# Edge-row fetches of a graph layer: 18 chunks moved to ScalarE's DMA queue, the shares of SP and Pool reset

### What is the reference?

```python
h = jnp.maximum(_layernorm(x, axis=-1), 0.0)
hx = jnp.einsum('ni,rio->rno', h, weight)
msg = hx[edge_type, src]
agg = jax.ops.segment_sum(msg, dst, num_segments=num_nodes)
out = x + agg * 0.5 ** 0.5 + h_bias + (h @ loop_weight) * 0.5 ** 0.5
```

### What does the change do?

SP's list becomes 36 chunks (three in every eight steps). A second list of 18 chunks, the fifth chunk (k = 4) of every fifth step from step 8 on, goes to ScalarE, which fetches 26 (or 25) rows of one such chunk at the end of each of its first 90 turns, into 2 buffers of their own. Pool's buffers become 15. The list's addresses are awaited by ScalarE before its first turn.

```diff
-    NB = 17
+    NB = 15
     SB = 3
+    AB = 2
...
     SYNC_K = K // 2
-    SYNC_STEPS = [range(4, STEPS - 1, 5), range(6, STEPS - 1, 5)]
+    SYNC_STEPS = [range(3, STEPS - 1, 8), range(6, STEPS - 1, 8), range(8, STEPS - 1, 8)]
+    SCALAR_K = 4
+    SCALAR_STEPS = range(8, STEPS - 1, 5)
+    SCALAR_ROWS = [(0, 26), (26, 52), (52, 77), (77, 103), (103, 128)]
...
-        rows = sb("rows", [P, NB + SB, 2 * D], fp16)
+        rows = sb("rows", [P, NB + SB + AB, 2 * D], fp16)
...
+            def fetch_rows(t):
+                j, (a, b) = t // len(SCALAR_ROWS), SCALAR_ROWS[t % len(SCALAR_ROWS)]
+                if a == 0 and j >= AB:
+                    act.wait_ge(summed, scalar_chunks[j - AB] + 1)
+                q = listed.index(scalar_chunks[j])
+                _, start = nc.values_load_multi_w_load_instructions(
+                    row_offsets[q:q + 1, a:b], engines=[mybir.EngineType.Activation],
...
+                for p in range(a, b):
+                    act.dma_start(rows[p:p + 1, NB + SB + j % AB, :].bitcast(mybir.dt.uint8),
+                                  table_bytes[:, bass.ds(start[p - a], ROW_BYTES)]).then_inc(scalar_landed[j % AB], 16)
...
+                act.wait_ge(list_ready, 1)
                 for t in range(TILES - 2):
                     stage_tile(t)
                     copy_hT(t)
...
                     if raw_step(t + 2) is not None:
                         scale_raw(raw_step(t + 2))
+                    if t < len(SCALAR_ROWS) * len(scalar_chunks):
+                        fetch_rows(t)
...
+                        elif c in scalar_chunks:
+                            j = scalar_chunks.index(c)
+                            pe.wait_ge(scalar_landed[j % AB], 16 * P * (j // AB + 1))
+                            now = rows[:, NB + SB + j % AB, :]
```

More of the change, by code:

```diff
@@ L72, in relational_graph_layer @@
     list_ranges = [(K * steps[0] + SYNC_K, K * steps.step, len(steps)) for steps in SYNC_STEPS]
+    scalar_chunks = [K * s + SCALAR_K for s in SCALAR_STEPS]
+    list_ranges.append((K * SCALAR_STEPS[0] + SCALAR_K, K * SCALAR_STEPS.step, len(SCALAR_STEPS)))
     listed = [a + d * i for a, d, n in list_ranges for i in range(n)]
@@ L210, in relational_graph_layer @@
         sync_landed = [sem(f"sync_rows_landed{b}") for b in range(SB)]
+        scalar_landed = [sem(f"scalar_rows_landed{b}") for b in range(AB)]
         list_split = sem("listed_sources_split")
@@ L504, in store_tile @@
                 act.dma_start(out[t * P:t * P + n, :], result[0:n, t % 2, :]).then_inc(stored[t % 2], 16)
+            def fetch_rows(t):
[5 more added lines that the diff above has]
+                    row_offsets[q:q + 1, a:b], engines=[mybir.EngineType.Activation],
+                    min_val=0, max_val=(N - 1) * ROW_BYTES,
+                    skip_runtime_bounds_check_because="the sources of edges are nodes")
+                for p in range(a, b):
+                    act.dma_start(rows[p:p + 1, NB + SB + j % AB, :].bitcast(mybir.dt.uint8),
+                                  table_bytes[:, bass.ds(start[p - a], ROW_BYTES)]).then_inc(scalar_landed[j % AB], 16)
             def copy_hT(t, to=own_hT):
```

### What did one profiled run look like?

How to read it: one execution, slowest core, us unless ns; L and a number is a source line. 1 busy time by engine, 2 the same in 40 slices (tenths; PEclk the granted TensorE clock), 3 DMA queues, 4 the chain that set the end, 5 groups by cost and what they waited for, 6 DMA issues and landing times.

```text
span 2084.1 us, 40498 instructions
## 1 busy us (share of the span) xinstructions
PE 1542.8 (74%) x10568; PEld 1190.6 (57%) x10568; DVE 1321.9 (63%) x4144; ACT 529.2 (25%) x525; POOL 1546.1 (74%) x1631
## 2 busy tenths in 40 slices
PE   0027788788888778788788788787788787778777
PEld 0015566666666666566566566565566565666556
DVE  7755666666666666666766666766756665756552
ACT  5731321321321321321312312312312222312120
POOL 7777777777777777777777777777777777777772
PEclk9999888888898898888988888889888898888898
DMA  9964444444444444444444444444444444444441
GB/s 357 336 220 121 130 124 131 131 124 131 131 124 131 131 122 132 130 124 131 132 123 131 131 124 131 131 124 131 131 124 131 125 130 130 123 129 131 118 131 53
DMA packets 137080, 290.37 MB, mean 139 GB/s; under 512 B 36190, under 2 KB 80986, under 8 KB 133774
## 3 DMA queue, kind: packets, MB, share of 16 engines
q0 software_dynamic: 77904, 212.83, 35.2%
q10 hardware_dynamic: 44034, 51.22, 7.2%
q1 hardware_dynamic: 14908, 23.71, 3.5%
HBM read 262.02 MB, written 25.60 MB: 138 GB/s over the span
## 4 chain that ended last, share of the span: by engine, by line
POOL 34%; PE 21%; issue 15%; SPq 15%; DMA 13%; DVE 1%; ACT 1%; DVEq 0%; POOLq 0%; ACTq 0%
POOL rows L391 33%; PE psum L892 13%; SPq L317 12%; DMA rows<-h_table,src_i 8%; PE psum L957 5%; DMA h_table<-room 4%; SPq L312 3%; PE psum L897 1%; PE psum L885 1%; DMA rows<-h_table 1%; DMA room<-x 1%; PE psum L943 1%; ACT psum L457 1%; DVE room L758 0%; DVE stats L582 0%
## 5 line engine op out<-in xcount | busy, mean ns | idle before, releaser
L391 POOL DMA_INDIRECT rows<-h_table,src_i x1527 | 1451.4, 950 | 472.7 <-issue 431.1
L758 DVE TENSOR_TENSOR room<-room,psum 128x256 f32 x1661 | 696.4, 419 | 635.8 <-PE psum L957 552.0
L892 PE MATMUL psum<-w_sb,room 128*128 128x256 f32 x3072 | 1028.2, 454 | 11.0 <-DVE result L722 11.0
L957 PE MATMUL psum<-onehot,rows 128*128 128x128 f16 x6260 | 666.6, 237 | 407.6 <-DMA rows<-h_table,src_i 344.3
L957 PEld LDWEIGHTS psum<-onehot,rows 128*128 128x128 f16 x6260 | 478.5, 106 | 698.6 <-DMA rows<-h_table,src_i 458.1
L892 PEld LDWEIGHTS psum<-w_sb,room 128*128 128x128 f32 x3072 | 607.4, 225 | 64.5 <-ACT room L484 8.6
L484 ACT COPY room<-room 128x2048 f32<-128x2048 f32 x96 | 182.3, 1898 | 1328.4 <-DVE room L758 1277.0
L697 DVE TENSOR_SCALAR onehot<-lane,base_i 128x128 f16<-128x128 f16 x1565 | 428.4, 275 | 64.4 <-DVE room L758 0.5
L486 ACT COPY room<-zeros 128x2048 f32<-128x2048 f32 x96 | 182.3, 1899 | 3.1
L897 PE MATMUL psum<-w_sb,own_hT 128*128 128x256 f32 x384 | 121.4, 399 | 0.0
L380 POOL DMA_INDIRECT raw<-x,src_i x96 | 93.7, 976 | 31.3 <-issue 29.0
(11 more groups left out here) (55 smaller groups left out, 304.0 us busy)
## 6 DMA issues: line engine op xcount, KB each, us to landing
rows<-h_table SPq DMA_DIRECT2D x4864, 1.0 KB
rows<-h_table,src_i POOLq DMA_INDIRECT x1527
own<-h_table ACTq DMA_DIRECT2D x97, 128.0 KB
own_x<-x ACTq DMA_DIRECT2D x97, 128.0 KB
out<-result ACTq DMA_DIRECT2D x97, 128.0 KB
room<-x SPq DMA_DIRECT2D x12, 1024.0 KB, 7.2
h_table<-room ACTq DMA_DIRECT2D x12, 1024.0 KB, 7.3
w_sb<-weight SPq DMA_DIRECT2D x2, 1024.0 KB
```

What stands on the lines that cost most here:

```text
L391: nc.gpsimd.indirect_dma_start(out=rows[:, q % NB, :], out_offset=None, in_=table[:, :], in_offset=bass.IndirectOffsetOnAxis(ap=src_i[:, c ...
L758: nc.vector.tensor_tensor(window, window, sum_of(c).rearrange("p (a w) -> p a w", w=W), ALU.add).then_inc(added, 1)
L892: nc.tensor.matmul(ps_out[:, 0:D], stage[:, m, :], w_sb[:, h, r, :], start=(m == 0), stop=False)
L957: last = nc.tensor.matmul(sum_of(c)[:, h * P:(h + 1) * P], now[:, part * D + h * P:part * D + (h + 1) * P], onehot[:, k, :], start=(part = ...
```

### How fast was the old version?

| what | value |
| --- | --- |
| median of 3 runs | 2087.11 us (2086.81 to 2088.41) |
| profiled execution | 2085.94 us, span 2084.1 us |
| granted TensorE clock, mean | 0.875 of full speed |
| PE busy | 1542.8 us (74%) |
| POOL busy | 1546.1 us (74%) |
| DVE busy | 1321.9 us (63%) |
| ACT busy | 529.2 us (25%) |
| share of the chain that ended last | POOL 34%, PE 21%, issue 15%, SPq 15%, DMA 13% |

### Did it help?

The kernel now needs 1.8% less time.

The changed kernel takes 2049.52 us (median of 4 runs, 2048.95 to 2051.0) against 2086.96 us for the kernel before in the same comparison: a ratio of 0.9822, 95% interval 0.9805 to 0.9839, or some 37 us less. The forecast was 2068 us, 2055 to 2094.

What follows compares the result with a forecast made beforehand. The prediction took Pool's gathers to set the end, with SP level: 2087 us, less 20 for fewer gathers, less 9 for stalls gone, plus 10 for held-up staging, gave 2068 us, range 2055 to 2094.

Steps and rivals of the forecast that it cites:

- Pool's gathers set the end; late SP rows are absorbed: Pool's gathers run almost gapless to 2049.9 us; late SP rows cost TensorE 58.7 us, nearly all absorbed by the buffers.
- 9 us for Pool's waits: With SP's chunk due about every 51.5 us, which 50.2 us just meets, most stalls go: up to some 9 us gained.
- 16 gathers at 1.254 us, 20 us: On Pool, 54 listed chunks instead of 38 leave 1,511 gathers, 16 fewer at 1.254 us each: 20 us less.
- 10 us for eleven held-up staging copies: ScalarE's fetch delays staging in eleven turns, TensorE waits about 4.6 us each, 51 us; Pool's lookahead absorbs most, 10 us charged.
- a row dearer on ScalarE: At 0.6 us per row, 26 rows overflow ScalarE's gap by 1.6 us in 90 turns: 2211 us; slower had chance 0.19.
- SP's 0.39 us for a row: On ScalarE, a fetched row was priced as on SP, 0.39 us, so 26 rows take 10.2 us.
- the 14 us it had read: In an ordinary turn ScalarE is free from 1018.5 us to the next staging near 1032.6, so 26 rows fit.

### Why was the prediction off?

**The cause.** Before the change the kernel ended when SP's row fetches did. SP issued 38 chunks of 128 rows back to back at 50.2 us each, from 132.4 to 2038.5 us; its list was spaced so that a chunk was due every 2.5 of the kernel's 98 steps, at Pool's own pace 2.5 x 1,527 / 98 x 1.253 = 48.8 us, so it lost over 1 us with each chunk, until from 1438 us on its rows came too late. In the last 584 us the chain that ended last ran through SP's queue for 45.6% of the time, and TensorE, and through the buffers Pool, waited for its rows. The change gave SP 36 chunks and Pool 16 gathers less, and the whole gain needed both. With SP's 36 chunks alone, and two gathers more for Pool, the kernel took 2070.9 us, 14 us less than before; with ScalarE's 18 chunks but SP's old 38, it took 2095.5 us, 10 us more than before. With both it took 2049.5 us.

**"Pool's gathers set the end; late SP rows are absorbed": the step that failed.** The forecast took SP for level with Pool and its late rows for nearly harmless, and counted 9 us for Pool's waits on them. That term came out near, in part by luck: 10.5 us went, some 7 of them waits, the rest slightly shorter gathers. But it was taken for the whole of SP's part. The rows of SP's last chunk came so late that 34.2 us lay behind Pool's last gather, and only 27.1 us lie there now. With SP's 36 chunks alone, and Pool's two gathers more, it was 27.3 us, so the difference belongs to SP. These 7.1 us were not in the sum. They could have been read: SP's last fetch at 2038.5 us, with a chunk due in the last but one step, stood in the same trace as Pool's last gather at 2049.9 us, and that chain stood in the trace too. Busy time level on two queues was read as one of them waiting a little; what counts is which of them runs without any slack to the end.

**16 gathers at 1.254 us, 20 us: right.** Pool now sets the end alone, at 1.253 us for a gather and without a wait. The step from SP's relief alone to the full change fits as well: 18 gathers at 1.253 us are 22.6 us, and 2070.9 - 2049.5 = 21.4 us were measured (in two comparisons, in which the kernel before differs by 1.8 us).

**10 us for eleven held-up staging copies: wrong by its whole size.** In eleven turns ScalarE also scales raw rows, and the fetch behind that holds back ScalarE's copy of the finished tile to `stage`, which TensorE then multiplies; the forecast put 4.6 us on each stall, 51 us in all, and charged 10 us of it to the kernel. The stalls came as described (1.2 to 6.0 us, 43 us together), but they did not reach Pool: behind its first gather it has no gap above 0.4 us. With no row fetched in those turns, TensorE's waits for the copy vanished and the time stayed at 2048.4 us. It is Pool's lookahead that absorbs them: with 11 of its 15 buffers in use Pool waited behind seven of the stalls, and the kernel took 2062.6 us. A wait on an engine that is not the bottleneck was charged although the buffers between it and the bottleneck had just been found long enough.

**Together:** 2087 - 20 - 10.5 - 7.1 + 0.7 (a later start) = 2050 us. This divides up the difference of the two profiles and proves nothing by itself. The forecast's 2068 us is too high by the 10 us charged and the 7.1 us missed, and by 1 to 2 us of smaller terms.

**The other side, a row dearer on ScalarE:** the forecast took SP's 0.39 us for a row, and saw the kernel near 2211 us if it were 0.6 us. It came nearer to that than forecast, although the room was larger than the 14 us it had read: after its work up to 1018.5 us ScalarE's next copy before the change began at 1033.9 us and not near 1032.6. The fetch itself is cheap, 26 rows in 8.6 to 9.1 us, but in three of five turns the load of the addresses ahead of it took 5.6 to 6.3 us instead of the 2.2 us of SP, so that the two together took 14.0 to 15.3 us (14.6 us for 26 rows are 0.56 us for each). In six ordinary turns the fetch did hold back the copy; TensorE waited behind one of them, 3.2 us, and Pool behind none. The likely reason is that the products begin only with the sixth chunk of a step; no run tests it.

### What carries over to other kernels?

Where two queues feed the same consumer in a fixed order, compare for each the time at which its rows arrive with the time at which they are due, up to the end. A queue that never pauses and falls a little behind with each chunk becomes the bound, however small the waits look that it causes, and what is taken from the other alone is worth nothing (here 18 gathers less made 10 us more). That it never pauses is not enough: after the change SP still issues chunk behind chunk, but its list is spaced wider, it has issued its last row at 1950.7 us, and no one waits for it. A hold-up counts only as far as it gets through the buffers to the queue that sets the end; look there, not at the engine that stands. And of two queues nearly level, relieve the one that is the bound first, then both: SP's relief alone brought 14 us, Pool's alone nothing.

### What did the hardware show beyond this?

Before ScalarE fetches a piece of a chunk, 25 or 26 rows, it loads their addresses into registers, and this load has two durations. The view of its line in the changed kernel, first all, then one turn each:

```profile
L518 ACTq TENSOR_LOAD <-row_offsets x90: 1919/5796/6256, 176.2 to 1899.5; - x90
...
L518 ACTq TENSOR_LOAD <-row_offsets x1: 5821/5821/5821, 586.8 to 586.8; - x1
...
L518 ACTq TENSOR_LOAD <-row_offsets x1: 1940/1940/1940, 604.8 to 604.8; - x1
...
L518 ACTq TENSOR_LOAD <-row_offsets x1: 5839/5839/5839, 622.3 to 622.3; - x1
```

By the program's order these three load the pieces that begin at rows 26, 52 and 77 of the list. The timeline of the same kernel shows the fetches behind the first of these loads:

```profile
586.31 0.44 ACTq L506 DMA_DIRECT2D own_x<-x  x1
592.68 8.73 ACTq L523 DMA_DIRECT2D rows<-h_table  x26
601.52 1.90 ACT L491 COPY room<-room 128x2048 f32<-128x2048 f32 x1 [14.35 <-issue]
```

The size is not what differs, 25 or 26 words of 4 bytes. The pieces that begin at a multiple of four words (0 and 52) took 1.9 to 2.4 us, and those at 26, 77 and 103 took 5.6 to 6.3 us. With no fetch in the turns that scale raw rows, the chunks were cut otherwise: there 58 of 79 pieces began at a multiple of four words and took 2.0 to 2.6 us, although 44 of them had 32 words, and the 21 that began at 25, 51 and 102 took 5.7 to 6.2 us. That the start's alignment is the reason fits all of these; it was not isolated by a run of its own.

A row costs ScalarE about 0.34 us to issue (26 in 8.6 to 9.1 us) where SP needs 0.31 us between loads. With ScalarE fetching beside it, SP's chunk rose from 50.2 us to (1950.7 - 133.0) / 36 = 50.5 us; with the new list and no fetches on ScalarE it had stayed at 50.1 us. The Trainium skill, page "DMA: Bandwidth & Descriptors", section "Issuing engines are not separate DMA queues", says that issuing from several engines saves the sequencer's issue time only, and that this is usually small beside the transfer. The traces fit the first half: the DMA engines' busy share in the steady stretch was 0.44 to 0.45 before and after. The second half holds for a single DMA (0.31 us between two issues on SP, 1.74 us from the issue of the last row to its landing), but not for a chunk: its 128 DMAs of 1 KB were issued one after the other and kept SP 50.2 us, while the last landed 1.74 us after its issue.
